# First attention stage of a fused six-stage kernel: joined value and output weights, a segment mask by matmul, softmax from PSUM, and the global rows spread by DMA

### What does this kernel compute?

```python
def _L0_attn_ref(x, Wq, bq, Wk, bk, Wv, bv, Wo, bo):      # D = 128, SEG = 32, SCALE = 8 ** -0.5
    xs = x.reshape(B, n_seg, SEG, D)
    Q, K, V = (jnp.einsum('bnsd,ed->bnse', xs, W) + b for W, b in ((Wq, bq), (Wk, bk), (Wv, bv)))
    attn = softmax(jnp.einsum('bnse,bnte->bnst', Q, K) * SCALE)
    local = jnp.einsum('bnst,bnte->bnse', attn, V)            # attention inside each segment of 32
    summ = xs[:, :, 0, :]                                     # the first token of each segment
    Qg, Kg, Vg = (jnp.einsum('bnd,ed->bne', summ, W) + b for W, b in ((Wq, bq), (Wk, bk), (Wv, bv)))
    attn_g = softmax(jnp.einsum('bne,bme->bnm', Qg, Kg) * SCALE)
    global_out = jnp.einsum('bnm,bme->bne', attn_g, Vg)       # one row per segment
    out = (local + global_out[:, :, None, :]).reshape(B, L, D)
    return jnp.einsum('bld,ed->ble', out, Wo) + bo
...
x = x + _L0_attn_ref(_layernorm(x, axis=-1), ...)
```

### Which lines change?

The value weights and the output weights are multiplied once at the start of the stage (Wv is now laid out unturned), so that the product of attention and values is already in output coordinates. The value bias, twice, and the output bias are folded into one constant row that is added to the global rows; the product with the output weights, the bias steps on ScalarE and GpSimd and the sum on GpSimd are gone. A matmul of two constant operands, made in the setup, puts -2^100 into the bank where a key is of another segment, and the score products accumulate onto it. VectorE takes the maximum over whole rows of the bank; ScalarE then takes four exponentials a chunk straight from the bank, with the row's maximum as bias and the row's sum accumulated. The division by the sum is part of the residual, now four operations a chunk. The global rows are stored to a memory outside the core and read back by four DMAs, each row 32 times, into a tensor as large as x; GpSimd adds it to x, three chunks behind.

```diff
+        self.global_dram = nc.dram_tensor("global_dram", (TOKENS // SEG, P), F32, kind="Internal").ap()
+        self.seg_rows, self.seg_block = sb("seg_rows", [P, P], F32R), sb("seg_block", [P, CH], F32R)
...
+            nc.gpsimd.memset(seg_in, 1.0).then_inc(seg_step, 1)
+            nc.gpsimd.memset(seg_out, -BLOCKED).then_inc(seg_step, 1)
+            pool.wait_ge(seg_step, 2)
+            nc.gpsimd.affine_select(out=seg_in, in_=seg_in, compare_op=ALU.is_equal, fill=0.0, base=0,
+                                    pattern=[[1, SPT], [0, SEG]], channel_multiplier=-1).then_inc(seg_step, 1)
+            nc.gpsimd.affine_select(out=seg_out, in_=seg_out, compare_op=ALU.not_equal, fill=0.0, base=0,
+                                    pattern=[[0, TPC], [1, SPT], [0, SEG]], channel_multiplier=-1).then_inc(seg_step, 1)
             nc.gpsimd.memset(raw_b2, 0.0).then_inc(sel_step, 1)
...
+            nc.scalar.activation(chip.seg_rows[:].rearrange("p (g s) -> p g s", g=SPT), seg_in, ACT.Copy).then_inc(
+                sel_made, 1)
+            nc.scalar.activation(chip.seg_block[:].rearrange("p (t g s) -> p t g s", t=TPC, g=SPT), seg_out,
+                                 ACT.Copy).then_inc(sel_made, 1)
             act.wait_ge(loaded_small, 48)
...
+            sp.wait_ge(g_dve, G_ATT + 1)
+            sp.dma_start(chip.global_dram, g_out).then_inc(g_stored, 16)
+            sp.wait_ge(g_stored, 16)
+            rows = chip.global_dram.rearrange("(t g) d -> g t d", g=SPT)
+            for g in range(SPT):
+                sp.dma_start(g_add[SEG * g:SEG * (g + 1)], across(rows[g:g + 1], [SEG, TILES, P])).then_inc(g_spread, 16)
+            sp.wait_ge(g_spread, 16 * SPT)
...
+            def join_weights():
+                nc.tensor.matmul(chip.bank[LOCAL][:, 0:P], chip.mats[:, MAT["v0"]], chip.mats[:, MAT["o0"]],
+                                 start=True, stop=True).then_inc(vo_mm, 1)
+                pe.wait_ge(bias_made, 1)
+                nc.tensor.matmul(chip.bank[ATT][:, 0:P], bv_wide, chip.mats[:, MAT["o0"]], start=True,
+                                 stop=True).then_inc(vo_mm, 1)
...
             def v_step(c, p):
+                if known(c) == 0:
+                    pe.wait_ge(vo_kept, 1)
...
-                                            chip.mats[:, MAT["v0"]], start=True, stop=True)
+                                            vo, start=True, stop=True)
...
             def scores(c):
+                wait(pe, exp_done, TPC * c)
+                nc.tensor.matmul(chip.bank[SCORES][:], chip.seg_rows[:], chip.seg_block[:], start=True, stop=False)
...
+                                            k_t[:, t * P:(t + 1) * P], start=False, stop=t == TPC - 1)
...
             def att_turn_step(c):
-                pe.wait_ge(soft_step, SOFT * c + SOFT)
+                pe.wait_ge(exp_done, TPC * c + TPC)
+                wait(pe, att_kept, c)
                 for t in range(TPC):
...
             def local_step(c, p):
...
+                if known(c) == 0:
+                    pe.wait_ge(bias_made, 2)
+                else:
+                    wait(pe, x_new, TPC * c)
                 for t in range(TPC):
-                    last = nc.tensor.matmul(chip.bank[LOCAL][:, t * P:(t + 1) * P], v_tok[:, p, t * P:(t + 1) * P],
-                                            att_t[:, t * P:(t + 1) * P], start=True, stop=True)
+                    last = nc.tensor.matmul(chip.bank[LOCAL][:, t * P:(t + 1) * P], att_t[:, t * P:(t + 1) * P],
+                                            v_tok[:, p, t * P:(t + 1) * P], start=True, stop=True)
...
-            def out_step(c):
...
-                if known(c) not in (0, 1, 2):
-                    out_step(c - OUT_LAG)
...
+            join_weights()
             chunks_three(pe, body)
-            out_step(NCH - 3)
             att_turn_step(NCH - 1)
             ahead.logits_step(pe, 0, 0)
             local_step(NCH - 1, 1)
-            out_step(NCH - 2)
-            out_step(NCH - 1)
             ahead.rows_turn_step(pe, 0, 0)
...
             def v_step(c, p):
                 act.wait_ge(v_mm, c + 1)
+                wait(act, local_mm, c - 1)
...
-            def exp_step(c):
...
-            def local_step(c):
...
+            def exp_step(c, p):
+                act.wait_ge(top_turned, c + 1)
+                wait(act, att_turn, c)
+                for t in range(TPC):
+                    nc.scalar.activation(att[:, t, :], chip.bank[SCORES][:, t * P:(t + 1) * P], ACT.Exp,
+                                         bias=minus_top[:, t:t + 1], scale=SCALE,
+                                         accum_out=total[:, p, t:t + 1]).then_inc(exp_done, 1)
...
+                if known(c) != 0:
+                    exp_step(c - 1, 1 - p)
                 qk_step(c)
                 v_step(c, p)
                 if known(c) != 0:
...
-                exp_step(c)
...
-                if known(c) != 0:
-                    local_step(c - 1)
...
+            act.wait_ge(vo_mm, 1)
+            nc.scalar.activation(vo, chip.bank[LOCAL][:, 0:P], ACT.Copy).then_inc(vo_kept, 1)
             chunks_three(act, body)
+            exp_step(NCH - 1, 1)
-            local_step(NCH - 1)
...
-            def softmax_first(c):
...
+            def softmax_top(c):
                 dve.wait_ge(scores_done, c + 1)
-                wait(dve, soft_step, r)
-                for g in range(SPT):
-                    rows = slice(SEG * g, SEG * (g + 1))
-                    nc.vector.tensor_copy(sc[rows], chip.bank[SCORES][rows, :].rearrange(tiles, t=TPC)[
-                        :, :, rows]).then_inc(soft_step, 1)
-                dve.wait_ge(soft_step, r + SPT)
...
-            def softmax_second(c):
...
-                wait(dve, att_turn, c)
-                for g in range(SPT):
-                    rows = slice(SEG * g, SEG * (g + 1))
-                    nc.vector.tensor_tensor(att[rows, :, rows], ex[rows], across(inv[rows].unsqueeze(2), [SEG, TPC, SEG]),
-                                            ALU.mult).then_inc(soft_step, 1)
...
-            def residual(c):
...
+                wait(dve, top_turned, c)
+                nc.vector.tensor_reduce(top, chip.bank[SCORES][:].rearrange(tiles, t=TPC), AX.X, ALU.max).then_inc(
+                    top_done, 1)
+                dve.wait_ge(top_done, c + 1)
+                wait(dve, exp_done, TPC * c)
+                nc.vector.tensor_scalar(minus_top, top, -SCALE, None, ALU.mult).then_inc(top_turned, 1)
+            def invert(c, p):
+                dve.wait_ge(exp_done, TPC * c + TPC)
+                nc.vector.reciprocal(inverse[:, p, :], total[:, p, :]).then_inc(inverted, 1)
+            def residual(c, p):
+                dve.wait_ge(local_mm, c + 1)
+                wait_alone(dve, inverted, c + 1, chip.sem("dve_passed"))
+                for t in range(TPC):
+                    tile = x[:, bass.ds(TPC * c + t, 1), :]
+                    nc.vector.scalar_tensor_tensor(out=tile, in0=chip.bank[LOCAL][:, t * P:(t + 1) * P].unsqueeze(1),
+                                                   scalar=inverse[:, p, t:t + 1], in1=tile, op0=ALU.mult,
+                                                   op1=ALU.add).then_inc(x_new, 1)
...
+                if part == 4:
+                    dve.wait_ge(g_pe, 5)
+                    nc.vector.tensor_tensor(g_out, g_bank[:, 0:P], const, ALU.add).then_inc(g_dve, 1)
...
             def body(c, p):
                 f, n, q = coming(front, ahead, c, p)
+                if known(c) == NCH - 1:
+                    dve.wait_ge(g_added, 1)
                 f.moments_step(dve, n, q)
                 if known(c) != 0:
-                    softmax_second(c - 1)
+                    invert(c - 1, 1 - p)
+                if known(c) not in (0, 1):
+                    residual(c - 2, p)
...
                 f.normed_step(dve, n, q)
-                softmax_first(c)
-                if known(c) not in (0, 1, 2):
-                    residual(c - OUT_LAG)
+                softmax_top(c)
+                if known(c) == 2:
+                    between_firsts(4)
...
+            nc.vector.tensor_scalar(bv_wide, across(chip.cols[:, COL["bv"]], [P, P]), 2.0, None, ALU.mult).then_inc(
+                bias_made, 1)
+            dve.wait_ge(vo_mm, 2)
+            nc.vector.tensor_tensor(const, chip.bank[ATT][:, 0:P], chip.rows[:, ROW["bo"]], ALU.add).then_inc(
+                bias_made, 1)
             chunks_three(dve, body)
-            softmax_second(NCH - 1)
-            residual(NCH - 3)
+            residual(NCH - 2, 0)
             ahead.keep_step(dve, 0, 0)
             ahead.split_step(dve, 0, 0)
+            invert(NCH - 1, 1)
             ahead.route_first(dve, 0, 0)
-            residual(NCH - 2)
-            residual(NCH - 1)
+            residual(NCH - 1, 1)
             ahead.route_second(dve, 0, 0)
...
-            def add_bias(c):
...
+            def add_global(c):
+                pool.wait_ge(g_spread, 16 * SPT)
```

(132 more changed lines are left out.)

### Where does the old version spend its time?

The page is one execution under the profiler, slowest core; times in us unless marked ns, Lnnn a source line. Parts: engine busy times, 40 slices in busy tenths (PEclk is TensorE's granted clock), DMA queues, the critical chain, the costliest instruction groups (busy, mean ns, idle before and its releaser), DMA issues. The chain is left out here.

```text
span 932.9 us, 15245 instructions
## 1 busy us (share of the span) xinstructions
PE 839.1 (90%) x3931; PEld 628.8 (67%) x3931; DVE 724.7 (78%) x2379; ACT 493.6 (53%) x885; POOL 162.9 (17%) x269
## 2 busy tenths in 40 slices
PE   3789999999996785999999999699999658899998
PEld 3777767676764664777666767487777328677776
DVE  4877888889886896688889889777776785677673
ACT  1227777787763452877777776133333447233333
POOL 3610121212002343012121010001010434010100
PEclk9899999999997898999999999899999999899999
DMA  8002222222120000222221122000000000000001
GB/s 260 26 29 65 91 92 91 91 91 59 56 68 3 1 1 6 86 92 92 91 91 52 46 83 92 1 0 1 0 0 1 0 0 1 1 13 12 22 11 34
DMA packets 25616, 43.18 MB, mean 46 GB/s; under 512 B 2721, under 2 KB 7265, under 8 KB 25314
## 3 DMA queue, kind: packets, MB, share of 16 engines
q1 hardware_dynamic: 25570, 42.64, 14.0%
HBM read 40.20 MB, written 2.36 MB: 46 GB/s over the span
## 5 line engine op out<-in xcount | busy, mean ns | idle before, releaser
L949 ACT ACTIVATE room<-bank,cols 128x512 f32<-128x512 f32 x256 | 170.4, 683 | 84.0 <-PE bank L860 83.3
L1272 ACT ACTIVATE hid_hi<-bank 128x512 fp32r<-128x512 f32 x128 | 75.2, 598 | 116.5 <-PE bank L1215 116.5
L1300 DVE SCALAR_TENSOR_TENSOR hid_lo<-bank,hid_hi 128x512 fp32r<-128x512 f32 x128 | 86.7, 687 | 63.0 <-ACT hid_hi L1272 63.0
L1022 DVE SCALAR_TENSOR_TENSOR room<-bank,cols,room 128x512 f32<-128x512 f32 x128 | 95.4, 745 | 49.0 <-PE bank L874 44.8
L860 PE MATMUL bank<-xt_hi,ew_hi 128*128 128x512 f32 x256 | 127.0, 496 | 1.7 <-PEq L1383 1.1
L881 PE MATMUL bank<-room,ew 128*128 128x512 f32 x256 | 120.3, 592 | 0.0
L493 POOL TENSOR_SCALAR powed<-moments 128x4 f32<-128x4 f32 x48 | 9.7, 202 | 627.1 <-DVE moments L481 627.1
L860 PE MATMUL bank<-xt_lo,ew_hi 128*128 128x512 f32 x256 | 102.3, 399 | 0.0
L860 PE MATMUL bank<-xt_hi,ew_lo 128*128 128x512 f32 x256 | 101.5, 397 | 0.0
L1056 DVE TENSOR_TENSOR hid_lo<-room,hid_hi 128x512 fp32r<-128x512 f32 x128 | 82.2, 683 | 8.0 <-ACT hid_hi L958 8.0
L1033 DVE TENSOR_TENSOR room<-room 128x512 f32<-128x512 f32 x112 | 76.3, 681 | 0.2
(11 more groups left out here) (234 smaller groups left out, 1723.8 us busy)
## 6 DMA issues: line engine op xcount, KB each, us to landing
room<-w_rows_dram SPq DMA_DIRECT2D x128, 256.0 KB, 5.1
out<-x SPq DMA_DIRECT2D x8, 256.0 KB, 2.3
room<-in_ew SPq DMA_DIRECT2D x1, 1024.0 KB
ew<-in_ew SPq DMA_DIRECT2D x1, 1024.0 KB, 4.6
room<-in_w SPq DMA_DIRECT2D x2, 512.0 KB
mats<-in_mats SPq DMA_DIRECT2D x1, 596.0 KB, 5.1
rows<-in_rows SPq DMA_DIRECT2D x1, 340.5 KB, 3.5
w_rows_dram<-w_rows SPq DMA_DIRECT2D x16, 16.0 KB
```

The costliest lines, as they stand in the source:

```text
L949: nc.scalar.activation(hid[:, u % 8, :], chip.bank[H[u % 4]][:], ACT.Gelu, bias=chip.cols[:, COL["eb1"]][:, u:u + 1]).then_inc(gelu_done, 1)
L1022: nc.vector.scalar_tensor_tensor(out=weighted[:, e % WEIGHTED, :] if e else moe[:, p, :], in0=chip.bank[OUT[e % 2]][:], scalar=chip.cols[: ...
L1272: nc.scalar.activation(chip.hid_hi[:, u, :], chip.bank[H[u % 4]][:], ACT.Relu).then_inc(hi_done, 1)
L1300: nc.vector.scalar_tensor_tensor(out=chip.hid_lo[:, u, :], in0=chip.bank[H[u % 4]][:], scalar=0.0, in1=chip.hid_hi[:, u, :].bitcast(F32), ...
```

### How fast was the old version?

| | |
|---|---|
| time, median of 3 runs | 936.12 us (936.06 to 936.51) |
| profiled execution: its own time | 934.62 us |
| its span in the trace | 932.9 us |
| TensorE (PE) busy | 839.1 us, 90% |
| VectorE (DVE) busy | 724.7 us, 78% |
| ScalarE (ACT) busy | 493.6 us, 53% |
| GpSimd (POOL) busy | 162.9 us, 17% |
| DMA | 43.18 MB, mean 46 GB/s |

### What was expected?

VectorE's block copies and products were taken to set the first attention stage's pace; -10 (chunks) - 3 (drain) + 6 (spread) + 1 (weights, masks, start) = -6 us, so 930 us, range 920 to 940.

### What happened to the run time?

The kernel needs nearly the same time, 0.41% less.

The changed kernel took 932.85 us (median of six runs, 931.09 to 933.97) against 936.32 us for the kernel before in runs beside it: a ratio of 0.9959, 95% interval 0.9947 to 0.9972. That is 3.5 us, or 0.4%, faster. The profiled execution itself took 933.97 us, its span is 932.1 us. The page's busy times changed little (TensorE 839.7 us, VectorE 707.6, ScalarE 497.3, GpSimd 157.4); what is new is a stall in the middle of the stage.

A forecast was written before the change was run, and what follows sets the result against it.

The forecast's parts named there:

- The shorter chunks: First attention stage: VectorE loses 2.6 us of copies and products, gains 0.7 us; 1.2 us less per chunk, -10 us for eight.
- The reason given: Mid-stage, a chunk starts every 7.65 us; VectorE sets the pace by four block copies (286 ns) and four block products (368 ns).
- The wait for the spread: GpSimd in chunk 3 stands behind the global rows' trip through memory, ahead of chunk 5's reciprocal deviations; charged +6 us.
- The landing: Global rows stored, then read back as 2 MB in 512-byte pieces: about 2 us for the store, 14 us in all.
- the load of x: Nearest profile row for the spread: loading x in 512-byte pieces took 12.3 us to land, beside other loads.
- the slack of about a chunk: Time GpSimd may stand in chunk 3 before VectorE wants the deviations for chunk 5: about 7.65 us.
- The end of the stage: Drain at the stage's end loses GpSimd's sum and the output product behind the last local product: -3 us.
- Joined weights, masks and start: Extra work for joined weights, masks and the start: charged +1 us.

### Why was the forecast right, and which of its sizes were off?

The change made the kernel 3.5 us faster, 936.32 to 932.85 us, where 6 us were forecast (930 us, with 920 to 940 us as the range). The main cause of so small a gain is one wait. With the spread's data ready in time (other data, sent at the beginning of the stage, the same 2 MB and the same additions; below, the early spread) the kernel took 921.23 us; with the true data and the additions merely two chunks later it took 922.76 us. About 10 us of the shortened chunks are paid back in that wait.

The mechanism of the forecast held, and the errors of its sizes offset each other in part: by the traces the first seven chunks gave 2.4 us more than forecast and the start cost 0.8 us less, while the wait cost 4.7 us more and the last chunk with the end gave 2.6 us less. That the sum came out near is partly luck, and the range, 20 us wide, would also have held no change at all.

**The shorter chunks, forecast at 1.2 us each, -10 us for eight: held in the steady chunks, too small in the first three.** With the early spread, where no wait disturbs them, chunks 0 to 6 took 47.4 us against 58.2 us before: -10.8 us, where seven times 1.2 us are 8.4 us. Chunks 3 to 6 went from 30.3 to 25.6 us, 1.2 us each, as forecast. The first three, with the work for the global rows between their steps, went from 27.9 to 21.8 us, 2.0 us each; the forecast took their pace from the later chunks. The reason given, that VectorE's block copies and products set the pace, is the larger part and not the whole. With the old softmax put back and all else kept, the additions five chunks behind, the kernel took 931.20 us against 922.76 us: 8.4 us are the softmax's. The rest goes with GpSimd's additions, as far as rows show: four block products took 2.2 to 2.3 us beside one and 1.2 us without, and in the first three chunks of the kernel before both groups of these products lay beside one. The granted clock over these chunks differs too, 0.81 before and 0.94 with the old softmax put back, so this part stays argued, and no run shows what the joined weights bring alone.

**The wait for the spread, forecast at +6 us: the mechanism held, the size was too small.** It cost 10.7 us (chunks 0 to 6: 58.0 us with the wait, 47.4 us with the early spread). The landing was well sized: 1.5 us for the store and 13.4 us for the spread, 15 us against 14 forecast by the load of x. What was mis-sized is what stands around it. First, the slack of about a chunk, 7.65 us, ends when VectorE wants the deviations, 8.6 us after the store began; but they come only 2.6 us after the landing: GpSimd makes the first addition (1.26 us) before them, and they take another 1.4 us. That makes 15.0 + 2.6 - 8.6 = 9.0 us, the wait on VectorE's row. Second, the restart is slow: TensorE, which had stood for 9.6 us, came back at a granted clock of 0.50, its lower level of 1.2 GHz, with 1.92 us for eight products that take 1.06 us elsewhere. The next addition of GpSimd also holds VectorE's normalizing (2.04 us for 1.12 us), but with the early spread it does so too (2.06 us), so this is no part of the 10.7 us.

**The end of the stage, forecast at -3 us: less was gained.** From the last chunk's query product to the next stage this stretch is 1.6 us shorter; with 1.2 us for that chunk it should have been 4.2 us. The copy, sum and output product behind the last local product are gone as forecast. But the granted clock over this stretch fell from 0.94 to 0.72, and GpSimd's additions hold VectorE at two steps. The timeline of the changed kernel there, TensorE's rows:

```profile
353.39 1.12 PE L564 MATMUL bank<-ident,xs 128*128 128x128 f32 x4 [2.54 <-DVE xs L540]
...
354.30 1.92 PE L1463 MATMUL bank<-room 128*128 128x128 f32 x8
...
359.85 1.88 PE L664 MATMUL bank<-mats,xt 128*128 128x8 f32 x8 [3.10 <-DVE xt_lo L606]
...
361.58 2.05 PE L1463 MATMUL bank<-room 128*128 128x128 f32 x8
```

Two rows of the kernel before, the product for the next stage's logits and a small VectorE operation behind it:

```profile
361.34 1.06 PE L649 MATMUL bank<-mats,xt 128*128 128x8 f32 x8 [1.97 <-DVE xt_lo L591]
...
367.61 0.19 DVE L726 TENSOR_TENSOR one_a<-one_a,pair_w 128x32 f32<-128x32 f32 x1
```

The groups of eight took 1.06, 1.06 and 1.14 us before. In the changed kernel the granted clock was 0.50 from 353.39 to 356.20 us and from 359.85 to 363.60, so TensorE ran at 1.2 GHz here, after idle times of 2.5 and 3.1 us: 2.6 us more on its rows. VectorE's cast beside an addition took 0.94 us for 0.43 us, and the small operation 1.27 us for 0.19 us. At two steps on the way to the next stage the loss can be read from the start times, counted from the last chunk's query product. The product for the logits starts 1.5 us earlier than before, and VectorE takes its result 0.7 us earlier: 0.8 us lost. The small operation starts 2.6 us earlier and ends 1.6 us earlier: 1.1 us lost, and 1.6 us is what remains. No run tried the end at the higher clock or with the additions elsewhere, so how the rest divides stays argued.

**Joined weights, masks and start, forecast at +1 us: nothing shows.** The first query product starts at 288.42 us against 288.25 us.

By the two traces the stage is 1.7 us shorter (82.02 to 80.30 us), by the medians the kernel is 3.5 us faster. The two profiled executions were not typical: 934.62 us is 1.7 us under the median of the kernel before, and 933.97 us is 1.1 us over that of the changed kernel, the slowest of its six. So the spans in the traces differ by 0.8 us only; that the rest of the kernel is 0.9 us longer there is not explained.

### What carries over to other kernels?

When a step goes from computing on the spot to a trip through memory, compare the landing not only with the engine that waits for the data but with what stands behind that wait in the same engine's program: here GpSimd stood for the data 12.0 us, and the deviations behind that wait kept VectorE waiting 9.0 us. Lengthening the distance between issue and use costs a line of code; here two chunks more were worth 10 us. And when the engine that sets the pace gets faster, look at how the others then run: at the end of this stage TensorE's granted clock fell from 0.94 to 0.72.

### What did the runs show of the hardware that was not expected?

An addition on GpSimd stops some VectorE operations altogether. In the kernel that adds five chunks behind, four additions run in a row at the end:

```profile
336.95 4.92 POOL L1689 TENSOR_TENSOR x<-x,room 128x512 f32<-128x512 f32 x4
337.03 4.93 DVE L540 TENSOR_SCALAR xs<-x,moments,r_std 128x128 f32<-128x128 f32 x4 [1.35 <-POOL keep_shift L530]
```

VectorE's four normalizing operations, 1.12 us in earlier chunks, where GpSimd made no addition beside them, took 4.93 us and ended with them. A single small operation shows it as well (the changed kernel, end of the stage):

```profile
364.94 1.26 POOL L1689 TENSOR_TENSOR x<-x,room 128x512 f32<-128x512 f32 x1 [6.16 <-DVE x L1607]
364.98 1.27 DVE L741 TENSOR_TENSOR one_a<-one_a,pair_w 128x32 f32<-128x32 f32 x1
```

The same operation took 0.19 us in the kernel before. The Trainium skill, page "SBUF — State Buffer", section "Who interferes with whom", says that VectorE and GpSimd share a pair of ports, and that a VectorE instruction in a mode that uses both of its port pairs, or with two inputs in SBUF, contends with GpSimd for it; in such a mode whoever issues first holds the pair for the whole instruction while the other blocks. Both rows agree with this, one with a scaling operation of VectorE and one with two operands in SBUF.
